# Two graph layers on one core: layer 1's weight applied inside layer 0

### What does this kernel compute?

```python
# layer 0: attention over the neighbours, residual, normalisation
scores = (x @ W @ a1)[:, None] + (ent @ W @ a2)[None, :]
e = where(adj > 0, leaky_relu(scores, 0.2), -9e15)
x = layernorm(x + elu(softmax(e, axis=1) @ ent + x))
# layer 1: mean over the neighbours, one linear map, residual, normalisation
a = (adj == 1)
x1 = a @ x / sum(a, axis=1)
x = layernorm(x + concatenate([x1, x], axis=1) @ weight + bias)
```

### What does the change do?

The map commutes with the neighbour sum, since the division by the degree acts on whole rows: `(a @ x / deg) @ weight[:64]` is `(a @ (x @ weight[:64])) / deg`. So each block's rows are multiplied by both halves of the weight within layer 0. TensorE transposes the block (`turn_x1`), VectorE copies the transposed rows to SBUF (`copy_x1T`), TensorE multiplies (`weigh_x1`), and VectorE splits the first half's product into the f16 parts and adds the second half's product, the rows themselves and the bias into what goes to `x1_d` (`split_yz`). For blocks 0 to 6 TensorE does this in the second unit of the next block of layer 0, at its steps 24 and 28; for block 7 behind the 7th and 8th group of layer 1's first block. In layer 1 the transposes, the multiplication and ScalarE's two copies are gone.

```diff
-        wt_s = sb("wt_s", [P, F], F32)
+        wt_s = sb("wt_s", [P, 2 * F], F32)
...
+        x1T = yb[:, :, :].rearrange("p t f -> p (t f)")
...
+        yz = ps[:, 6:8, :].rearrange("p h (n w) -> p n h w", w=P)
+        turn_x = ps[:, 7, :]
...
-            def split_x1(b):
+            def take_x1(b):
 
                 dve.wait_ge(var_out, b + 1)
-                V.tensor_tensor(ya[:], ya[:], over_f(mom[:, 7, :]), ALU.mult).then_inc(split_step, 1)
-                dve.wait_ge(split_step, b * 3 + 1)
-                V.tensor_copy(x16[:, :, 0:F], ya[:]).then_inc(split_step, 1)
+                V.tensor_tensor(ya[:], ya[:], over_f(mom[:, 7, :]), ALU.mult).then_inc(x1_in, 1)
+
+            def copy_x1T(b):
+
+                dve.wait_ge(x1_T, b + 1)
+                V.tensor_copy(x1T, turn_x).then_inc(x1T_in, 1)
+
+            def pairs(ap):
+                return ap.rearrange("p (n h) f -> p n h f", h=2)
+
+            def split_yz(b):
+
+                dve.wait_ge(yz_ps, b + 1)
+                V.tensor_copy(pairs(x16[:, :, 0:F]), yz[:, :, :, 0:F]).then_inc(split_step, 1)
+                V.tensor_tensor(pairs(ya[:]), pairs(ya[:]), yz[:, :, :, F:2 * F], ALU.add).then_inc(split_step, 1)
                 dve.wait_ge(split_step, b * 3 + 2)
-                V.tensor_tensor(yb[:], ya[:], x16[:, :, 0:F], ALU.subtract).then_inc(split_step, 1)
+                V.tensor_tensor(pairs(yb[:]), yz[:, :, :, 0:F], pairs(x16[:, :, 0:F]), ALU.subtract).then_inc(split_step, 1)
                 dve.wait_ge(split_step, b * 3 + 3)
-                V.tensor_scalar(x16[:, :, F:2 * F], yb[:], LO, None, ALU.mult).then_inc(x16_in, 1)
+                V.tensor_scalar(x16[:, :, F:2 * F], yb[:], LO, None, ALU.mult).then_inc(yz_read, 1)
+                if b == 0:
+                    dve.wait_ge(ld_1, 48)
+                V.tensor_tensor(ya[:], ya[:], over_t(bias_s[:]), ALU.add).then_inc(x16_in, 1)
...
                         if k == 6:
-                            split_x1(b - 2)
+                            take_x1(b - 2)
+                    if closes(u) and b >= 2:
+                        if k == 4:
+                            copy_x1T(b - 2)
+                        if k == 7:
+                            split_yz(b - 2)
...
             add_elu(last)
-            split_x1(last)
+            take_x1(last)
+            copy_x1T(last)
+            split_yz(last)
...
                 step(V.scalar_tensor_tensor(ya[:], agg[:, 0:IT, F:2 * F], 1.0 / LO, agg[:, 0:IT, 0:F],
                                             ALU.mult, ALU.add))
-                V.tensor_tensor(nx[:, :, 0:F], ya[:], over_f(mom[:, 0, :]), ALU.mult).then_inc(nx_in, 1)
-
                 V.memset(agg_ps[n], 0.0).then_inc(agg_free, 1)
 
-                dve.wait_ge(nx_ld, b * 16 + 16)
-                step(V.tensor_tensor(yb[:], xblk[:], over_t(bias_s[:]), ALU.add))
-                dve.wait_ge(y_ps, b + 1)
-                step(V.tensor_tensor(ya[:], ps[:, 6, :].rearrange("p (t f) -> p t f", f=F), yb[:], ALU.add))
+                step(V.tensor_tensor(ya[:], ya[:], over_f(mom[:, 0, :]), ALU.mult))
+                dve.wait_ge(z_ld, b * 16 + 16)
+                step(V.tensor_tensor(ya[:], ya[:], xblk[:], ALU.add))
                 norm(step, b + BLOCKS)
...
-                    .then_inc(nx_ld, 16)
-                act.wait_ge(nx_ld, b * 16 + 16)
-                A.copy(nx[:, :, F:2 * F], xblk[:]).then_inc(nx_x_in, 1)
-                act.wait_ge(nx_T, b + 1)
-                A.copy(nxT, turn.rearrange("p t w -> p (t w)")).then_inc(nxT_in, 1)
+                    .then_inc(z_ld, 16)
...
+            def turn_x1(b):
+
+                pe.wait_ge(x1_in, b + 1)
+                flat = ya[:, :, :].rearrange("p t f -> p (t f)")
+                for n in range(HT):
+                    ins = nc.tensor.transpose(turn_x[:, n * P:(n + 1) * P], flat[:, n * P:(n + 1) * P], ident[:, :])
+                ins.then_inc(x1_T, 1)
+
+            def weigh_x1(b):
+
+                pe.wait_ge(x1T_in, b + 1)
+                if b == 0:
+                    pe.wait_ge(ld_1, 48)
+                for t in range(IT):
+                    n, h = divmod(t, 2)
+                    ins = M(yz[:, n, h, :], x1T[h * F:(h + 1) * F, n * P:(n + 1) * P], wt_s[h * F:(h + 1) * F, :],
+                            start=True, stop=True)
+                ins.then_inc(yz_ps, 1)
...
+                        if opens(u) and UNITS[u][0] >= 2:
+                            pe.wait_ge(yz_read, UNITS[u][0] - 1)
                         turn_sums(u - 1)
...
+                    if closes(u) and UNITS[u][0] >= 1:
+                        if t == 24:
+                            if u + 1 < U:
+                                pe.wait_ge(rowst_in, u + 2)
+                            else:
+                                pe.wait_ge(evac_step, 2 * (U - 1))
+                            turn_x1(UNITS[u][0] - 1)
+                        if t == 28:
+                            weigh_x1(UNITS[u][0] - 1)
...
-            edges_of(0, 0, {}, True)
+            edges_of(0, 0, {6: lambda: turn_x1(BLOCKS - 1), 7: lambda: weigh_x1(BLOCKS - 1)}, True)
             with pe.Fori(0, BLOCKS // 2 - 1) as two:
-                edges_of(two * 2 + 1, 1, behind(two * 2))
-                edges_of(two * 2 + 2, 0, behind(two * 2 + 1))
-            edges_of(BLOCKS - 1, 1, behind(BLOCKS - 2))
-            turn_nx(BLOCKS - 1)
-            apply_weight(BLOCKS - 1)
+                edges_of(two * 2 + 1, 1, {})
+                edges_of(two * 2 + 2, 0, {})
+            edges_of(BLOCKS - 1, 1, {})
```

More of the change, by code:

```diff
@@ L163, in gnn_program @@
         agg = ent[:, 0:19, :].rearrange("p a b -> p (a b)")[:, 0:9 * XU].rearrange("p (t w) -> p t w", t=9)
-        nx = prob[:, 0, :].rearrange("p (t w) -> p t w", t=IT)
-        nxT = prob[:, 1, :]
+        x1T = yb[:, :, :].rearrange("p t f -> p (t f)")
         ps = ctx.enter_context(nc.psum_tensor("ps", [P, 8, HALF], F32))
@@ L235, in gnn_program @@
         agg_free = sem("agg_free")
[L236 to L241, removed]
+        x1_in = sem("x1_in")
+        x1_T = sem("x1_T")
+        x1T_in = sem("x1T_in")
+        yz_ps = sem("yz_ps")
+        yz_read = sem("yz_read")
+        z_ld = sem("z_ld")
         fin_step = sem("fin_step")
@@ L298, in _ @@
             load_xs(1)
-            sp.dma_start(wt_s[:], wt1).then_inc(ld_1, 16)
+            for h in range(2):
+                sp.dma_start(wt_s[h * F:(h + 1) * F, :].rearrange("f (k o) -> f k o", k=2),
+                             wt1.rearrange("(k f) o -> f k o", k=2)).then_inc(ld_1, 16)
             sp.dma_start(bias_s[:], bias1.to_broadcast([P, F])).then_inc(ld_1, 16)
@@ L324, in _ @@
                 if opens(u) and b >= 2:
-                    store_x1(b - 2)
+                    sp.wait_ge(x1_in, b - 1)
                     load_x(b - 1)
@@ L328, in _ @@
                     load_xs(b + 1)
+                if closes(u) and b >= 2:
+                    store_x1(b - 2)
                 if closes(u) and b >= 1 and b + 1 < BLOCKS:
@@ L336, in _ @@
                 edge_load(sp, 0, v)
+            sp.wait_ge(x1_in, BLOCKS - 1)
+            load_x(BLOCKS - 1)
             store_x1(BLOCKS - 2)
-            load_x(BLOCKS - 1)
             sp.wait_ge(x2_clear, 1)
@@ L655, in _ @@
                 if k == 5:
-                    split_x1(last - 1)
+                    take_x1(last - 1)
                 if k == 8:
                     evac(U - 2)
+                if k == 13:
+                    copy_x1T(last - 1)
+                if k == 15:
+                    split_yz(last - 1)
             dve.wait_ge(prob_in, BLOCKS * JT)
@@ L697, in layer1_end @@
                 assert at[0] == FIN
-            dve.wait_ge(ld_1, 32)
             layer1_end(0, 0, True)
@@ L935, in _ @@
             gather(G - 1, False)
-            pe.wait_ge(evac_step, 2 * (U - 1))
+            pe.wait_ge(yz_read, BLOCKS - 1)
             turn_sums(U - 1)
@@ L956, in edges_of @@
                         then[v]()
[L958 to L973, removed]
-            edges_of(0, 0, {}, True)
-            with pe.Fori(0, BLOCKS // 2 - 1) as two:
-                edges_of(two * 2 + 1, 1, behind(two * 2))
-                edges_of(two * 2 + 2, 0, behind(two * 2 + 1))
-            edges_of(BLOCKS - 1, 1, behind(BLOCKS - 2))
-            turn_nx(BLOCKS - 1)
-            apply_weight(BLOCKS - 1)
+            edges_of(0, 0, {6: lambda: turn_x1(BLOCKS - 1), 7: lambda: weigh_x1(BLOCKS - 1)}, True)
+            with pe.Fori(0, BLOCKS // 2 - 1) as two:
+                edges_of(two * 2 + 1, 1, {})
+                edges_of(two * 2 + 2, 0, {})
+            edges_of(BLOCKS - 1, 1, {})
 def kernel(x, adj, L0_gnn_entity_embs, L0_gnn_W, L0_gnn_a, L1_gnn_weight, L1_gnn_bias):
```

### Where does the old version spend its time?

One profiled execution on the slowest core, in us unless ns is written; L12 is line 12 of the kernel. 1 busy time (PEld: TensorE's weight loads), 2 busy tenths in 40 slices (PEclk: granted clock), 3 DMA queues, 4 the chain that ended last, 5 costly groups with the idle time before them and its releaser, 6 DMA issues.

```text
span 1613.5 us, 29748 instructions
## 1 busy us (share of the span) xinstructions
PE 1451.6 (90%) x12132; PEld 561.0 (35%) x12272; DVE 959.7 (59%) x1621; ACT 1185.4 (73%) x1153; POOL 347.8 (22%) x593
## 2 busy tenths in 40 slices
PE   6488877989999999999999999999999999989996
PEld 2122221222222222222222222222222249988996
DVE  7667776766587768667765876587662021323223
ACT  0487877989999999999999999999999960000000
POOL 2222323222222223232322323222210000000000
PEclk9698988999999999999999999999999999999998
DMA  7999999999999999999999999999964438968670
GB/s 193 217 189 185 180 212 186 181 166 200 195 150 211 188 195 159 221 183 176 171 213 187 159 197 193 203 159 205 190 126 114 121 53 298 331 232 296 224 239 21
DMA packets 140625, 303.29 MB, mean 188 GB/s; under 512 B 31985, under 2 KB 32049, under 8 KB 140361
## 3 DMA queue, kind: packets, MB, share of 16 engines
q0 software_dynamic: 80912, 210.93, 73.1%
q1 hardware_dynamic: 57273, 86.24, 16.8%
q10 hardware_dynamic: 2304, 4.20, 0.7%
HBM read 360.89 MB, written 75.56 MB: 271 GB/s over the span
## 4 chain that ended last, share of the span: by engine, by line
issue 36%; PE 25%; ACT 22%; DVE 9%; DMA 7%; POOL 1%; SPq 0%; POOLq 0%; ACTq 0%; DVEq 0%
ACT prob L728 19%; PE ps L898 11%; PE ps L901 6%; PE ps L888 6%; DMA edges<-edge 4%; ACT ps L719 3%; DMA off<-rowst 2%; DVE best L488 2%; DVE off L479 1%; DVE edge L483 1%; PE ps L859 1%; DMA ent<-ent_t 0%; DVE best L509 0%; PE ps L874 0%; ACT denT L737 0%
## 5 line engine op out<-in xcount | busy, mean ns | idle before, releaser
L728 ACT ACTIVATE prob<-ps,t_lo 125x1024 f32<-125x1024 f32 x528 | 579.2, 1097 | 70.3 <-PE ps L888 70.3
L719 ACT ACTIVATE ps<-s_bc,t_hi 125x1024 f32<-125x1024 f32 x528 | 590.3, 1118 | 15.9
L898 PE MATMUL ps<-prob,ent 125*64 125x512 f32 x2112 | 580.9, 629 | 17.0 <-ACT denT L737 17.0
L479 DVE TENSOR_SCALAR off<-adjb,code 125x1024 bf16<-125x1024 bf16 x528 | 236.7, 490 | 247.4 <-PE ps L888 247.0
L888 PE MATMUL ps<-off,negrow 128*128 128x512 bf16 x916 | 293.5, 390 | 66.5 <-DMA off<-rowst 36.2
L901 PE MATMUL ps<-prob,ones 125*32 125x256 f32 x4224 | 341.0, 395 | 0.0
L488 DVE TENSOR_TENSOR best<-best,off 125x2048 bf16<-125x2048 bf16 x264 | 321.2, 1216 | 0.0
L386 POOL DMA_DIRECT2D edges<-edge x264 | 148.7, 563 | 771.7 <-DVE edge L483 770.8
L950 PE MATMUL ps<-adjb,off 125*128 125x129 f16 x4224 | 247.5, 222 | 11.1 <-DVE ps L688 10.8
L950 PEld LDWEIGHTS ps<-adjb,off 125*128 125x128 fp8e4 x4224 | 245.9, 99 | 11.7 <-issue 11.1
L901 PEld LDWEIGHTS ps<-prob,ones 125*32 125x32 f32 x4224 | 83.6, 108 | 438.2 <-issue 438.2
(11 more groups left out here) (117 smaller groups left out, 450.7 us busy)
## 6 DMA issues: line engine op xcount, KB each, us to landing
adjb<-adj_t POOLq DMA_DIRECT2D x264, 512.0 KB, 14.1
edges<-edge POOLq DMA_DIRECT2D x264, 256.0 KB, 11.9
off<-edges SPq DMA_DIRECT2D x88, 768.0 KB, 5.1
s_bc<-s_row SPq DMA_DIRECT2D x8, 512.0 KB, 8.6
ent<-ent_t SPq DMA_DIRECT2D x1, 2112.0 KB, 8.1
x_d<-x SPq DMA_DIRECT2D x8, 260.0 KB, 23.2
xs<-x_t SPq DMA_DIRECT2D x8, 256.0 KB, 24.4
xblk<-x_t SPq DMA_DIRECT2D x8, 256.0 KB, 24.4
```

The lines of the kernel that those rows point to most:

```text
L479: V.tensor_scalar(off[0:J, s + n * IB:s + (n + 1) * IB], a[0:J, n * IB:(n + 1) * IB], 0.0, code[0:J, jt:jt + 1], ALU.is_le, ALU.max).then_ ...
L719: A.activation(score[g % 2][0:J], s_bc[0:J, b % 2, :], ACT.Relu, bias=t_hi[0:J, jt:jt + 1]).then_inc(relu_in, 1)
L728: A.activation(prob[0:J, g % PROBS, :], score[g % 2][0:J], ACT.Exp, bias=t_lo[0:J, jt:jt + 1]).then_inc(prob_in, 1)
L898: M(ps[h * F:(h + 1) * F, 4, :], ent[0:J, jt, :], pr[:, h * HALF:(h + 1) * HALF], start=fresh, stop=True, skip_group_check=True)
```

### What were the times without the change?

| what | value |
|---|---|
| time, median of 3 (lowest to highest) | 1611.32 us (1610.44 to 1614.19) |
| the profiled execution's own time, and its span | 1615.29 us, 1613.5 us |
| busy over the span: TensorE / ScalarE / VectorE | 90% / 73% / 59% |
| layer 0's last exp ends; its last sums are done | 1314.8 us; 1318.2 us |
| layer 1's first edge matmul starts; the last one ends | 1319.9 us; 1594.9 us |
| one VectorE operation over 128x512 f32 (most of them) | 0.69 us |
| one cast of 128x512 f32 to f16 on VectorE, from SBUF | 0.43 us |
| layer 1's TensorE idle time ahead of the edge matmuls, all 8 blocks | 10.8 us |

### What was expected?

TensorE was taken to bound layer 1; in layer 0 ScalarE was 97% and TensorE 94% busy. 1611.3 - 26 + 12.6 + 1.5 + 9 = 1608.4 us; predicted 1608.5 us, range 1600 to 1618 us.

### Faster or slower?

Change in run time: -1.0%.

The changed kernel takes 1596.38 us (median of 4, 1594.14 to 1598.86) against 1612.76 us before (median of 4): a ratio of 0.9898, with a 95% interval of 0.9880 to 0.9915. That is 16.4 us faster, where 2.8 us had been forecast. The profiled executions differ by 19.6 us, 1595.65 us against 1615.29 us (spans of 1593.8 and 1613.5 us): the profiled one of before was slower than each of its four timed ones. So differences of 1 to 3 us between the traces can be scatter.

What follows compares the result with a forecast made beforehand.

Steps and rivals of the forecast that it cites:

- layer 1's stream: TensorE's edge matmuls in layer 1: transposes (1.04 us) and weight matmuls (1.95 us) leave seven blocks, about 21 us saved.
- the lower clock behind the border: TensorE after its idle time between the layers: a lower clock may cost 1 to 2 us more, 1.5 us in the sum.
- the tail: Behind layer 1's last edge matmul: without transposes, copy and weight before the normalisation, about 5 us more go.
- the border: Between the layers: block 7's rows are stored late, so the two last groups start 12.6 us later, some 10 us idle.
- layer 0: Added TensorE work in layer 0's blocks: 1.3 us per block not absorbed, seven times, about 9 us paid.
- VectorE's added work: VectorE in layer 0: 2.8 us extra per block, fitting into its 30% of idle time.
- The weight itself: Weight matmuls added to TensorE in layer 0: 1.2 to 2.1 us per block, seven times.
- The other side: Layer 0 absorbs nothing, 2.6 us per block paid, late store costs 15 us: about 1619 us; chance of slower 0.30.

### Why the prediction missed: layer 0 cost next to nothing, and layer 1's gain arrived whole

The main cause of the 16.4 us is the TensorE time that left layer 1. A block of layer 1 went from 32.67 to 30.01 us. With the transposes, the weight matmuls and the copies simply left out of the old kernel's layer 1, and everything else as it was, the time fell by 25.6 us, to 1587.56; with transposes and weight matmuls on constant data put back into the changed kernel's layer 1, it rose by 21.8 us, to 1618.17. The border between the layers, where TensorE waits for the last block's rows to come back from DRAM, gives 10.9 us back. Layer 0, which now has this work, gives back 0.9 us in its last unit and nothing else that can be measured.

The forecast of 2.8 us missed by 13.6 us, and its terms, set against the stretches of the traces and the timed total, say where:

| term | forecast | shown |
|---|---|---|
| layer 1's stream, with the lower clock behind the border | -19.5 | -21.5 |
| the tail | -5 | -4.9 |
| the border | +12.6 | +10.9 |
| layer 0 | +9 | about -0.9, what the other three leave of the timed -16.4 |

**Layer 1's stream, forecast at -21 us, and 1.5 us back for the clock: right, in part by luck.** The traces show -21.5 us between the restart of the edge matmuls and the last block's sums. Per block it is 2.66 us and not the 2.99 us of the two busy times, because these overlap with their neighbours: 18.6 us for seven blocks. Two blocks, which start a pass of the loop, shrink by another 4.3 us together (39.83 and 41.10 us to 35.81 and 35.44, less 2 x 2.66), which the forecast did not have. Ahead of each TensorE waits 4.0 us instead of 5.4, which is all of it for the first block; the other traces have 4.0 to 5.0 us there, and what ends this wait is not shown. In the second block, the granted clock behind the wait was also lower before. The windows of 7.1 us behind the two waits, before (granted clock 0.76 and 0.57):

```profile
1421.30:1428.40 7.10, 7.10 (x97) 7.10 (x98) 0.00 (x0) 0.00 (x0) 0.00 (x0) 0.76 0.16 34
1493.80:1500.90 7.10, 7.03 (x74) 7.06 (x75) 0.00 (x0) 0.00 (x0) 0.00 (x0) 0.57 0.06 15
```

and in the changed kernel (0.76 and 0.80):

```profile
1422.90:1430.00 7.10, 7.08 (x96) 7.10 (x97) 4.89 (x9) 0.00 (x0) 1.64 (x1) 0.76 0.17 38
1488.60:1495.70 7.10, 7.00 (x101) 7.03 (x102) 5.01 (x9) 0.00 (x0) 1.64 (x1) 0.80 0.24 72
```

These 1.5 us of clock are scatter: the old kernel with the work left out of layer 1 has 0.61 at the second place. The first stretch behind the border is 1.4 us longer, at the lower clock, against the 1.5 us forecast.

**The tail, forecast at -5 us: right.** From the copy of the last block's sums to the normalisation it was 10.15 us and is 5.20 us.

**The border, forecast at +12.6 us: right, a little too high.** The restart of the edge matmuls moved from 25.0 to 35.9 us behind the first one, 10.9 us. Three reasons make most of the rest: the weight matmuls took 1.16 us here and not up to 1.9, VectorE's five operations 3.1 us and not 3.3, and the rows came back 9.3 us behind the last of these and not 9.8. With these transposes and weight matmuls two groups earlier the idle time fell from 9.56 to 3.96 us and the time by 3.6 us, to 1592.79, so their place behind the seventh and eighth group costs much of it.

**Layer 0, forecast at +9 us: wrong, and the step that failed.** The prediction charged a part of the added work to each block, 1.3 us of about 2.3, because both engines were nearly full over the stage (TensorE 94%, ScalarE 97%). The average is the wrong thing to read. ScalarE sets the pace of 2.18 us a step, and what TensorE must meet is one date per step: the mask, which it adds between ScalarE's relu and exp, has to be in place when the exp of the step comes up. In the timeline of the kernel before, near the end of such a unit,

```profile
1304.11 0.60 PE L888 MATMUL ps<-off,negrow 128*128 128x512 bf16 x2
...
1306.17 1.10 ACT L728 ACTIVATE prob<-ps,t_lo 125x1024 f32<-125x1024 f32 x1
```

the mask is ready 1.46 us ahead of its exp. An insertion below that margin isn't seen by ScalarE, and TensorE, which needs 2.12 us for a step when it is late, gains 0.065 us a step back. The change's insertions fit: about 0.5 us of transposes leave 1.05 us, four steps later the margin is 1.25 us, the 1.1 us of weight matmuls leave 0.23 us, and ScalarE's copies at the unit's border restore it (0.55 us ahead of them, 1.33 behind). The unit takes 71.50 us before and after. The weight matmuls alone done three times took 1.79 us more, 1.56 above what was left: ScalarE waited 1.55 us in each such unit, and the kernel took 1613.87 us, all of the gain gone. So the margin decides, not the share of idle time. VectorE's added work fitted, as forecast; by its operations it is 2.3 us a block and not 2.8.

The weight itself was also priced high, at 1.2 to 2.1 us. It took 1.16 us for 16 passes of 64x128, against 1.95 us for 16 passes of 128x64 in layer 1 before, though each pass now streams twice the columns. Successive matmuls use the upper and the lower 64 partitions in turn. The Trainium skill, TensorEngine Tiling (Array Packing), Key Properties, says that different tiles can load weights and multiply in parallel; these passes, which start 59 ns apart instead of 112, agree with it. No run keeps them to one half of the partitions, so that this is the reason is not shown.

**What was not foreseen in layer 0.** The profiled executions show layer 0 shorter by 4.1 us. One part has a place. Before, VectorE split the rows directly ahead of computing the logits that TensorE turns at the start of block 1's second unit. Now the split stands elsewhere. TensorE's wait, in the timeline of the kernel before,

```profile
347.52 0.37 PE L826 MATMUL ps<-ident,s_col 128*8 128x128 f32 x1 [3.40 <-DVE s_col L446]
```

and in that of the changed one:

```profile
344.18 0.27 PE L850 MATMUL ps<-ident,s_col 128*8 128x128 f32 x1 [1.99 <-DVE s_col L452]
```

The unit took 77.44 and 77.49 us in the two traces with the old layer 0, and 75.09, 74.99 and 75.52 us in three with the new one. No run moves the split alone. Against these 2.4 us stands the last unit of layer 0, 0.9 us longer. The rest is scatter: 2.5 us lie in block 1's first unit, which took 82.55 us in the kernel before, 79.63 in the other trace with the old layer 0 and 80.01 in the changed kernel, and 1.6 us in one long opening unit fewer. If the stretches of layer 1 are typical of the timed executions, which add up to -15.5 us, some 1 us is left for all of layer 0.

**The other side.** The way to a slower kernel, layer 0 absorbing nothing (1619 us), did not happen. In six of the seven closing units the insertions stayed below the margin, the longest by 0.23 us. In the seventh, the last of layer 0, the weight matmuls left 0.22 us at their own step and 0.29 at the next, but the last exp has no further relu ahead of it and so comes up 1.1 us sooner: ScalarE waited 0.77 us there. The forecast had no such date in it.

### What carries over to other kernels?

Where two engines work in lockstep, price an insertion into the one that doesn't set the pace by the margin of the step it lands in: the time between its product being ready and the consumer's start, read from the timeline at that step, less what earlier insertions have not yet recovered. Below the margin it was free here, with the two engines 94% and 97% busy; above it nearly every microsecond was paid (1.79 us more, with 0.23 us of margin left, made a unit 1.62 us longer). Look at the last steps too, where the pace changes: 0.9 us were lost there. And where work moves ahead of a store and a load that the next stage waits for, place it as soon as its input is there: two groups of edge matmuls earlier took 5.6 us from the wait and 3.6 us from the time.

### What did the runs show of the hardware?

The clock after a wait was less regular than forecast. After 9.56 us of idle time the edge matmuls ran at a granted clock of 0.51 (the 1.2 GHz level) for 3.3 us; after only 3.96 us they ran at 0.52 for 5.7 us. A saved wait of 5.6 us came with more matmul time at the lower level, and 3.6 us of it reached the time. Behind waits of 2.0 us in layer 0 the clock fell in some blocks and not in others (granted clock 0.77 and 1.00 over the 7 us behind two of them in one trace), which made a unit 79.7 us long instead of 78.1. The Trainium skill, TensorE: Matmul & The Clock Gate, Part 1, names these two levels and says that the clock is set by how busy the engine has been; the traces agree.

Fp32 matmuls on alternating halves of the partitions ran 16 passes of 128 columns in 1.16 us, starts 59 ns apart, although weights were loaded anew for every one (16 weight loads in the trace). Of 48 such passes the starts were 57 ns apart.
